# XT product before the level product, loads moved into the loop, a network spread over a row, and unread matmuls in a decoder kernel

### What is the reference?

```
x = x + spiking_delta_rule_attention(layernorm(x))   # 8 heads, keys 64, values 128, recurrent over 512 tokens,
                                                     # then y = z + (norm(heads) @ w_out) * gate, then a gated
                                                     # feed-forward (512 wide) on rms(y)
x = x + cross_attention(layernorm(x), ctx_1024)      # 16 heads of 64, 77 context tokens; q/k/v/out projections,
                                                     # out @ Wo + bo + residual, layernorm inside
x = x + sign_network(layernorm(x))                   # 256 -> 512 -> 512 -> 128, weights +1/-1 from k0, k1, k2,
                                                     # relu(.) * 2 after the first two layers
```

### What was edited?

In the loop TensorE makes XT right after X and the level product last, and VectorE adds XT right after X. The context and w_out are loaded while the loop runs, and VectorE scales w_out in the last but one round. In the tail the second layer of the sign network is cut into parts and laid around the next row's root, feed-forward and centring; the values' projection moves ahead of the spread root and to another bank; queries rotate over three banks rather than four; ScalarE keeps the weighed values of a block between two turned copies, and half of the last block's is done by VectorE; the gate's first product moves behind the out projection. Products whose result is never read (`turn_over`, ident by 512 columns of zT) stand where the first row has no row before it and the last pass has no row after it: 15 in the first row and 9 in the last pass.

```diff
+            @block.sync                                     # block of the loop
+            def _(sp):
+                sp.wait_ge(beta_mm, GATES)
+                sp.dma_start(ctx_sb, ctx_in.rearrange("b s d -> s b d")).then_inc(ctx_ld, 16)
+                sp.dma_start(wout_sb, w_out.rearrange("(h v) d -> v h d", v=DV)).then_inc(wout_ld, 16)
...
                             add_x(nxt, l)                   # VectorE, loop
                         spike(scan, h + 1)
+                        if nxt:
+                            add_xt(nxt, l)
+                        spike(scan, h + 2)
                         if aft:
                             prefix(aft, l)
...
-                        if nxt:
-                            add_xt(nxt, l)
...
+                    if cur and cur.it == ROUNDS - 2:
+                        scale_out()
...
                             make_x(nxt, l)                  # TensorE, loop
+                        if nxt:
+                            make_xt(nxt, l)
                         if aft:
                             level(aft, l)
-                        if nxt:
-                            make_xt(nxt, l)
...
-                        if a >= 4:                          # queries
-                            pe.wait_ge(q2_ok, b * XP + a - 3)
-                        pe.matmul(bank[4 + a % 4][:, :], Wq_sb[:, a, :], n1, start=True, stop=True).then_inc(q2_mm, 1)
+                        if a >= 3:
+                            pe.wait_ge(q2_ok, b * XP + a - 2)
+                        pe.matmul(bank[4 + a % 3][:, :], Wq_sb[:, a, :], n1, start=True, stop=True).then_inc(q2_mm, 1)
...
+                def turn_over(n, ps):
+                    for _ in range(n):
+                        pe.matmul(ps[:, :], ident[:, :], zT[:, 0:T], start=True, stop=True, skip_group_check=True)
...
                     if now:                                 # TensorE, tail
-                        front_u1(b)
+                        if b == 0:
+                            front_u1(b)
+                            turn_context()
+                            pe.wait_ge(wout_ok, 2 * HP)
                         front_out(b, (0,))
+                    else:
+                        turn_over(1, bank[4])
                     if b:
                         project_out(done)
+                        if now:
+                            front_u1(b)
...                                                          # front_out (1,2)(3,4)(5)(6)(7) becomes (1)(2,3)(4,5)(6)(7);
...                                                          # the last pass has turn_over 1, 2, 2, 1, 2 in their places
                     if b:
-                        connect_second(done, 0, bank[1])
+                        connect_second(done, 0, bank[1], (0, 1))
+                    else:
+                        turn_over(2, bank[1])
                     if now:
                         spread_root(b, 0)
+                    if b:
+                        connect_second(done, 0, bank[1], (2,))
+                    else:
+                        turn_over(1, bank[1])
+                    if now:
                         feed_forward(b)
+                    if b:
+                        connect_second(done, 0, bank[1], (3,))
+                    if now:
                         pe.wait_ge(x1_ok, b + 1)
                         pe.wait_ge(signs, 7)
                         centre(x1)
                         keys(b)
                         mean_square(b, 1)
+                        context_values(b)
                         spread_root(b, 1)
                         queries(b)
-                        context_values(b)
                         pe.wait_ge(kb_ok, b * 4 + 4)
-                        pe.wait_ge(vb_ok, b * 2 + 2)
                         pe.wait_ge(q2_ok, (b + 1) * XP)
                         scores(b, 0)
                     if b:
-                        connect_second(done, 1, bank[3])
+                        whole(done, 1)
+                    else:
+                        turn_over(4, bank[3])
...                                                          # the same after scores(b, 1); turn_over(2) in blocks 0 and 1
                             keep_turned(b, n, 0)            # ScalarE, tail
+                            if n:
+                                keep_weighed(b, n - 1)
                             keep_turned(b, n, 2)
...
-                            keep_weighed(b, n)
+                    if now:
+                        keep_weighed(b, NTB - 1)
...
+                def keep_weighed_late(b):                   # VectorE, tail
+                    ve.wait_ge(weigh_mm, (b + 1) * NTB)
+                    for a in range(4):
+                        last = ve.tensor_scalar(XO[:, 4 + a, (NTB - 1) * P:], bank[7][:, a * P:(a + 1) * P],
+                                                v("bv", 4 + a), None, ALU.add)
+                    last.then_inc(xo_late, 1)
```

More of the change, by code:

```diff
@@ L457, in _ @@
                             .then_inc(mconst, 1)
+        used[0] = 0
+        wout_sb = region([2 * HP, D])
+        ctx_sb = region([B, D])[0:S]
+        rows_start = used[0]
+        assert rows_start <= HP * P + HP * 2 * DK + HP * P
+        ctx_ld, wout_ld, wout_ok = sem("ctx_ld"), sem("wout_ld"), sem("wout_ok")
         used[0] = kept_end
@@ L756, in beta, with scale_out @@
                                             ALU.is_gt, ALU.mult).then_inc(beta_ok, 1)
+                def scale_out():
+                    ve.wait_ge(wout_ld, 16)
+                    for h in range(2 * HP):
+                        ve.tensor_scalar(wout_sb[:, h, :], wout_sb[:, h, :], v("w_hn", h), None, ALU.mult)\
+                            .then_inc(wout_ok, 1)
                 def spike(t, h):
@@ L770, in body @@
                         spike(scan, h + 1)
+                        if nxt:
+                            add_xt(nxt, l)
+                        spike(scan, h + 2)
                         if aft:
                             prefix(aft, l)
-                        spike(scan, h + 2)
+                        spike(scan, h + 3)
                         if aft:
                             suffix(aft, l)
-                        spike(scan, h + 3)
+                        spike(scan, h + 4)
                         if aft:
                             keep(aft, l)
-                        spike(scan, h + 4)
-                        if nxt:
-                            add_xt(nxt, l)
                         spike(scan, h + 5)
@@ L1111, in decoder_kernel @@
         late = gates[:, :, :, :].rearrange("p g a t -> p (g a t)")
-        late_at, used[0] = [0], 0
+        late_at, used[0] = [0], rows_start
         def late_region(shape):
@@ L1134, in decoder_kernel @@
         XO = Q2
-        wout_sb = region([2 * HP, D])
-        ctx_sb = region([B, D])[0:S]
         ctxT = region([B, S])
@@ L1167, in decoder_kernel @@
         tw = sem("tail_w")
-        ctx_ld = sem("ctx_ld")
-        wout_ld, wout_ok = sem("wout_ld"), sem("wout_ok")
         signs = sem("signs")
@@ L1182, in decoder_kernel @@
         turn_mm, turned_a, turned_v = sem("turn_mm"), sem("turned_a"), sem("turned_v")
-        weigh_mm, xo_done = sem("weigh_mm"), sem("xo_done")
+        weigh_mm, xo_done, xo_late = sem("weigh_mm"), sem("xo_done"), sem("xo_late")
         row_out, kept = sem("row_out"), sem("kept")
@@ L1197, in _ @@
             def _(sp):
-                sp.dma_start(ctx_sb, ctx_in.rearrange("b s d -> s b d")).then_inc(ctx_ld, 16)
-                sp.dma_start(wout_sb, w_out.rearrange("(h v) d -> v h d", v=DV)).then_inc(wout_ld, 16)
                 for dst, src in ((wff1_sb, w_ff1), (wff3_sb, w_ff3),
@@ L1261, in _, with turn_context @@
             def _(pe):
[L1262 to L1265, removed]
+                def turn_context():
+                    pe.wait_ge(ctx_ld, 16)
+                    for j in range(B):
+                        last = pe.transpose(bank[0][:, j * S:(j + 1) * S], ctx_sb[:, j, :], ident[0:S, 0:S])
+                    last.then_inc(ctx_mm, 1)
                 def centre(src):
@@ L1305, in connect_first, with connect_second @@
                             .then_inc(h1_mm, 1)
-                def connect_second(b, f, ps):
+                def connect_second(b, f, ps, parts):
                     pe.wait_ge(h1_ok, (b + 1) * F2)
@@ L1310, in connect_second @@
                         pe.wait_ge(h2_ok, b * F2 + f)
-                    for a in range(F2):
+                    for a in parts:
                         last = pe.matmul(ps[:, :], w1_sb[:, a, f * P:(f + 1) * P], H1(b)[:, a, :],
                                          start=a == 0, stop=a == F2 - 1)
-                    last.then_inc(h2_mm, 1)
+                        if a == F2 - 1:
+                            last.then_inc(h2_mm, 1)
                 def connect_third(b):
@@ L1352, in keys @@
                     pe.wait_ge(ctx_ok, 1)
-                    if b:
```

(71 more changed lines are left out.)

### What does the profiler show before the change?

How to read it: one execution, slowest core, us unless ns; L and a number is a source line. 1 busy time by engine, 2 the same in 40 slices (tenths; PEclk the granted TensorE clock), 3 DMA queues, 4 the chain that set the end, 5 groups by cost and what they waited for, 6 DMA issues and landing times. The chain is left out here.

```text
span 1317.8 us, 40766 instructions
## 1 busy us (share of the span) xinstructions
PE 1088.8 (83%) x17172; PEld 792.1 (60%) x17172; DVE 723.7 (55%) x2523; ACT 503.0 (38%) x1445; POOL 203.8 (15%) x381
## 2 busy tenths in 40 slices
PE   1577357999999999999999995777889889898867
PEld 1222126888888888888888883455447445545642
DVE  5657787787788878788665531252226134323500
ACT  1564111244444444444444333243244234424411
POOL 4000210112222112222211201111002001100200
PEclk9688655799999999999998887896989899999969
DMA  2000000000000000000000004000000000000000
GB/s 80 0 1 1 0 0 1 4 4 4 4 4 4 4 3 4 4 4 4 4 4 4 3 3 132 8 0 1 0 8 8 2 9 0 8 0 1 9 0 8
DMA packets 11219, 11.35 MB, mean 9 GB/s; under 512 B 1515, under 2 KB 9311, under 8 KB 11039
## 3 DMA queue, kind: packets, MB, share of 16 engines
q1 hardware_dynamic: 11039, 8.75, 2.2%
HBM read 7.70 MB, written 1.05 MB: 7 GB/s over the span
## 5 line engine op out<-in xcount | busy, mean ns | idle before, releaser
L830 PE MATMUL banks<-work 64*64 64x64 f32 x3072 | 110.0, 236 | 9.6 <-DVE gates L712 6.3
L1006 ACT COPY work<-banks 128x128 f32<-128x128 f32 x160 | 42.9, 268 | 180.9 <-PE banks L860 180.9
L860 PE MATMUL banks<-work,gates 64*64 64x32 f32 x2560 | 109.7, 224 | 1.2 <-issue 1.1
L717 DVE TENSOR_TENSOR work<-work,banks 128x128 f32<-128x128 f32 x128 | 37.0, 289 | 131.5 <-PE banks L870 130.5
L298 DVE SCALAR_TENSOR_TENSOR gates<-mom,gates 128x16 f32<-128x16 f32 x512 | 100.5, 196 | 10.5 <-ACT gates L414 5.9
L880 PE MATMUL banks<-work 64*64 64x32 f32 x2560 | 106.2, 223 | 0.0
L870 PEld LDWEIGHTS banks<-work 64*64 64x64 f32 x2048 | 77.2, 141 | 46.9 <-ACT work L1006 23.5
L870 PE MATMUL banks<-work 64*64 64x32 f32 x2048 | 87.1, 226 | 19.6 <-DVE work L722 16.9
L860 PEld LDWEIGHTS banks<-work,gates 64*64 64x64 f32 x2560 | 95.5, 141 | 12.0 <-issue 11.4
L712 DVE COPY_PREDICATED gates<-work,banks 128x256 f32<-128x256 uint32 x192 | 101.3, 528 | 1.1
L302 DVE SCALAR_TENSOR_TENSOR mom<-gates 128x16 f32<-128x16 f32 x512 | 98.0, 191 | 5.9
(11 more groups left out here) (225 smaller groups left out, 2380.2 us busy)
## 6 DMA issues: line engine op xcount, KB each, us to landing
work<-in_x_dram SPq DMA_DIRECT2D x4, 256.0 KB, 4.3
out_dram<-work SPq DMA_DIRECT2D x4, 256.0 KB, 3.5
gates<-in_w_ff_dram SPq DMA_DIRECT2D x3, 256.0 KB, 4.6
wv_sb<-in_wv_dram SPq DMA_DIRECT2D x1, 512.0 KB, 4.7
work<-in_w_out_dram SPq DMA_DIRECT2D x1, 512.0 KB, 4.9
gates<-in_x_Wq_dram SPq DMA_DIRECT2D x1, 512.0 KB, 6.3
gates<-in_x_Wk_dram SPq DMA_DIRECT2D x1, 512.0 KB, 6.9
gates<-in_x_Wv_dram SPq DMA_DIRECT2D x1, 512.0 KB, 7.8
```

What stands on the lines that cost most here:

```text
L830: last = pe.matmul(level_out(l)[to, a], KS[rows, n.two, hp], late[rows, hp], start=True, stop=True)
L860: last = pe.matmul(packed(psZX, l)[rows, hp], EA[rows, n.three, l, hp], first_half(X, l)[rows, hp], start=True, stop=True)
L1006: ac.copy(first_half(Z[:, l - 1], l), packed(psZX, l)).then_inc(z_ok, 1)
```

### How long did it take before?

| what | value |
|---|---|
| profiled execution | 1319.52 us, span 1317.8 us, mean granted TensorE clock 0.892 |
| TensorE busy | 1088.8 us (83%) |
| VectorE busy | 723.7 us (55%) |
| ScalarE busy | 503.0 us (38%) |
| GpSimd busy | 203.8 us (15%) |
| loop (to 806 us), tail (from 806 us) | the tail is 512 us of the span |
| TensorE in 600 to 780 us | busy 170.92 of 180, granted clock 0.95 |
| TensorE in 800 to 820 us | busy 8.97 of 20, granted clock 0.66 |
| TensorE in 1020 to 1080 us | busy 52.59 of 60, granted clock 0.94 |
| TensorE in 1260 to 1280, 1280 to 1300 us | busy 14.41 and 15.72 of 20, clock 0.76 and 0.77 |

### Did it help?

Faster: a run takes 5.7% less time than it did.

The kernel takes 1244.05 us (median of 4 runs, 1233.73 to 1248.79) against 1317.73 us before, a ratio of 0.943 with a 95% interval of 0.935 to 0.950: 74 us less. The forecast was faster, at 1276 us, and its range went down to 1256 us. The profiled execution took 1248.79 us.

What follows compares the result with a forecast made beforehand. TensorE was taken to bound the kernel in loop and tail. Terms 7 + 6.5 + 15 + 4 + 7 + 5, about 44 us, gave 1274 us; 1276 us was forecast, range 1256 to 1298 us.

Steps and rivals of the forecast that it cites:

- the clock's term: In the tail, filled holes should keep the clock up: some 2.5 us for each of three passes, 7 us.
- 4 us were counted for that whole row: In the tail's first row, 4 us gained, beside 5 us for each of three passes from closed holes.
- The loop's term: In the loop, X's wait for the added XT goes; half counted over some 500 us, about 7 us.
- The values' projection in the hole ahead of the queries: In a steady tail pass, a hole of 1.34 us, now with the values' projection inside.
- The turned attention weights: In a steady tail pass, two holes of 1.79 us; the copy now comes ahead of the weighed values.
- The start of the tail: With w_out loaded and scaled in the loop, the first product starts about 1 us after the last copy: 6.5 us.
- The last pass: At the tail's end, 5 us remain after unread products, 0.86 us each, have pushed past holes of 0.7 to 1.3 us.
- The way to a slower kernel: In the loop, the later level product delays five levels of 32 rounds by 0.2 us: 32 us; slower's chance 0.02.
- holes reappear elsewhere: Whole kernel: 1276 us taken instead of the summed 1274 us, because such holes partly reappear elsewhere.

### Why was the prediction right in its signs and wrong in its size?

The kernel became 74 us faster (1317.7 to 1244.1 us); 44 us were summed up and 42 forecast. The main cause of the outcome is that several short waits of TensorE were closed together in the cross attention of each of the four sequences (rows), which gave back the waits and also the high clock behind them: attention fell by 36 us over the four rows. In the whole part behind the loop (the tail: one pass per row, each with the end of the row before it, and a last pass that ends the last row), the same products took 33 us less and 23 us of idle time went. With one of the moves undone, the values' projection, the tail was 10 us longer; with another undone, ScalarE's order of copies, 20 us. The second cause is the order of the products in the loop, worth 12 us in the first twenty of its 32 rounds alone.

- *The step that failed: the size of the clock's term.* The prediction gave the clock 7 us for the three steady passes, next to 5 us for the last pass, and nothing for the first row. The sum read the slow query products (9.81 us for eight, which take 7.13 at the full clock) as a loss of 2.5 us per pass and looked for no other. The loss stood in more places: the missing clock times the length was 54 us of the tail before and is 15 us after, and the same products took 33 us less where 12 were counted. The first row's attention had a clock of 0.80 and fell by 11 us; 4 us were counted for that whole row. With only ScalarE's order undone (it copies the weighed values behind both turned copies again, and VectorE takes no half of the last block), attention takes 20 us more, and the first row's products run at the low clock for 20 us from the end of one wait of 3.4 us on.
- *The loop's term, 7 us, was the second that was too small.* The mechanism was right: product X waited for the XT that VectorE had added. Half was taken off because ScalarE's copy comes close behind. Nothing took the wait's place, and a round went from 17.9 to 17.3 us. With the order undone the kernel took 13 us more by the ratios, and its loop 15 us more. The two profiled loops, before and after, differ by 22 us; the rest lies in the last rounds, where the clock was 0.86 before and 0.94 after, but with the old order also 0.95, so that part isn't the order's.
- *The values' projection in the hole ahead of the queries* (where TensorE waits for the root of the norm). It was counted as the hole, 1.34 us. With it moved back the tail took 10 us more, 2.6 us per row, and 9 of them are longer products: the 32 query products took 37.9 us, not 28.5. In the kernel before, two products that nobody reads in the same hole, with nothing moved, brought them from 36.2 to 28.5 us, so for the queries it is the filled hole, not which work fills it. But the four rows' attention stayed at 274.7 us against 275.2, because the clock now fell later in the row. By these two runs the hole pays where the waits behind it are closed as well; the time of the second kernel as a whole, a ratio of 0.997 (0.993 to 1.002), leaves room for up to 9 us. The Trainium skill, page "TensorE: Matmul & The Clock Gate", section "A second HAM failure mode: psum-queue depth-cycling", tells of another kernel, in bf16, in which micro-idle times between groups of products were frequent enough for the clock to swing between its two levels. These traces agree, with holes of 1.35 and 0.85 us ahead of the slow queries.
- *The turned attention weights, counted as two waits of 1.79 us in each pass.* In the third pass they fell to 0.38 us, but the weighing behind them waits 1.12 and 1.30 us where it waited 0.46 and 0.90. As waits they gave 1.8 us there rather than 3.6. With ScalarE's order undone, 9.5 of the tail's 20 us were the clock.
- *The start of the tail, 6.5 us* for loading and scaling w_out in the loop: 6.8 us. (The 7.7 us wait that it was taken from ran from the start of the last copy to the output projection's first product; small products on the context ran in between.) *The last pass, 5 us* for products that nobody reads: 5.3 us. Taking all such products away cost 5.0 us there, and adding them alone to the kernel before gave 5.3 us. In the first row they shortened the feed-forward (29.2 us, 32.0 without them) but not the attention (58.4 us, 57.1 without them). They take 24.7 us of TensorE, where 20 were put down.
- *The way to a slower kernel*, a later level product delaying each of the five levels of a round by 0.2 us, did not come: TensorE's waits for the kept level were 2.7 us in 350 us of loop. The 1335 us named for it don't follow from its terms, as 32 and 20 us on top of 1318 make 1370 before any gain is taken off.

The prediction's own rows showed slow products behind short holes; 2 us were taken off because holes reappear elsewhere, where more was to be added because the clock comes back. Not tried by themselves: the loads and the scaling of w_out in the loop, the parts of the sign network laid round the next row's feed-forward (6 us over three rows), and the three banks of the queries.

### What carries over to other kernels?

Where TensorE is nearly always busy and the granted clock of a stretch is below 1, price a hole of 1 to 4 us by the products behind it as well: compare their duration with the same group at full clock (28.5 against 36.2 us here), and sum the missing clock over the stretches before summing waits. Such a price holds for a row as a whole: the hole ahead of the queries, filled alone, gave the queries 7.7 us and the row nothing, while opening it again in the finished kernel cost 10 us. Fill such holes with work that has to be done anyway; unread products are for stretches in which none is left, as in a last pass. In a software pipeline, make first what the next step of the same chain waits for, and leave the product of the other chain to cover its latency.

### What did the runs show of the hardware?

- The clock fell around the queries in every row of the three kernels with the hole ahead of them open, and in no row of the five with it filled: 36.2 to 37.9 us for the 32 query products, or 28.5 us to the tenth. The waits ahead of them were only 1.35 and 0.85 us, and TensorE was busy 88% of such a pass before. With the hole alone filled in the kernel before, the clock fell later instead: in the third row 0.77 up to the first maximum and 1.00 behind it became 1.00 and 0.91.
- The granted clock has the two levels 0.5 and 1.0 in these traces. The Trainium skill, page "TensorE: Matmul & The Clock Gate", section "What's actually happening", says that the low level is the default and activity releases it; the last pass agrees, at 0.82 without and 1.00 with nine more products, which nobody reads.
- The Trainium skill, page "TensorE: Matmul & The Clock Gate", section "Terms", gives the penalty as the time at the low level times the share of the clock missing. In the tail the missing share times the length fell by 39 us and the same work took 33 us less: here it is an upper bound, since some of the time at the low level is idle.
